# Rests in two pieces, an earlier layout of unit 1, mixes over the raw weights, and matmuls on zeros at two places

**Trace summary.** How to read it: one execution, slowest core, us unless ns; L and a number is a source line. 1 busy time by engine, 2 the same in 40 slices (tenths; PEclk the granted TensorE clock), 3 DMA queues, 4 the chain that set the end, 5 groups by cost and what they waited for, 6 DMA issues and landing times. The chain is left out here.

```text
span 385.2 us, 6028 instructions; the slowest of 8 cores (379.2 to 385.2 us)
## 1 busy us (share of the span) xinstructions
PE 352.5 (92%) x1714; PEld 237.6 (62%) x1714; DVE 234.9 (61%) x527; ACT 165.0 (43%) x330; POOL 265.6 (69%) x352
## 2 busy tenths in 40 slices
PE   7987899689999899999999999899997999988995
PEld 3756578355665656766666567576754665746762
DVE  3875770369566745685568457837766167774352
ACT  2531524244445245543644354425453255646351
POOL 7648629567878577877788678766796747592670
PEclk9998899999999899999999999989999799999999
DMA  7868109604920491029403930193029500000011
GB/s 196 227 145 194 45 10 221 128 2 113 214 58 0 106 222 30 2 65 216 102 4 72 218 67 0 25 225 81 2 82 222 108 1 2 1 0 0 2 44 65
DMA packets 18671, 33.89 MB, mean 88 GB/s; under 512 B 4048, under 2 KB 11216, under 8 KB 18640
## 3 DMA queue, kind: packets, MB, share of 16 engines
q1 hardware_dynamic: 17616, 32.28, 36.5%
q10 hardware_dynamic: 1024, 1.24, 1.4%
HBM read 7.22 MB, written 1.05 MB: 21 GB/s over the span
## 5 line engine op out<-in xcount | busy, mean ns | idle before, releaser
L1109 POOL TENSOR_TENSOR acc_sb<-acc_sb,p_sb 128x512 f32<-128x512 f32 (+3 forms) x154 | 149.2, 1001 | 24.4 <-PE y_ps L641 24.4
L836 ACT ACTIVATE p_sb<-st_ps 128x512 f32<-128x512 f32 (+3 forms) x160 | 72.6, 467 | 100.6 <-PE st_ps L628 87.1
L627 PE MATMUL st_ps<-q,k 128*128 128x512 f32 (+1 forms) x192 | 75.8, 395 | 7.3 <-ACT p_sb L836 5.8
L987 DVE CUSTOM_DVE_ANT_0 masked<-g_ps,mask_b 128x256 bf16<-128x256 f32 (+3 forms) x128 | 61.9, 501 | 29.4 <-PE g_ps L607 29.2
L607 PE MATMUL g_ps<-k,q 128*128 128x384 f32 (+3 forms) x192 | 65.3, 382 | 11.5 <-DVE far_max L987 3.3
L1096 POOL TENSOR_SCALAR_AFFINE_SELECT p_sb<-p_sb 128x128 f32<-128x128 f32 x112 | 37.4, 354 | 47.8 <-ACT p_sb L836 47.3
L628 PE MATMUL st_ps<-q,k 65*128 65x512 f32 (+1 forms) x192 | 67.4, 351 | 0.0
L641 PE MATMUL y_ps<-p_sb,v 128*64 128x512 f32 (+3 forms) x320 | 58.4, 478 | 1.4 <-POOL p_sb L1096 1.4
L607 PEld LDWEIGHTS g_ps<-k,q 128*128 128x128 f32 (+1 forms) x192 | 35.1, 190 | 38.1 <-issue 13.6
L991 DVE TENSOR_REDUCE far_low<-g_ps 128x1 f32<-128x384 f32 (+1 forms) x64 | 41.7, 652 | 22.3 <-PE g_ps L607 22.1
L627 PEld LDWEIGHTS st_ps<-q,k 128*128 128x128 f32 x192 | 36.5, 190 | 24.6 <-ACT p_sb L836 11.3
(11 more groups left out here) (108 smaller groups left out, 528.2 us busy)
## 6 DMA issues: line engine op xcount, KB each, us to landing
k<-parts SPq DMA_DIRECT2D x84, 128.0 KB, 4.0
q<-parts SPq DMA_DIRECT2D x28, 256.0 KB, 4.1
q<-parts SPq DMA_DIRECT2D x32, 128.0 KB, 3.9
w_raw<-wqk SPq DMA_DIRECT2D x7, 256.0 KB, 4.2
out_acc<-x SPq DMA_DIRECT2D x4, 256.0 KB, 5.4
wv_raw<-wv SPq DMA_DIRECT2D x4, 256.0 KB, 5.0
wo_sb<-wo SPq DMA_DIRECT2D x1, 1024.0 KB, 7.3
k<-parts SPq DMA_DIRECT2D x16, 64.0 KB, 2.9
```

What stands on the lines that cost most here:

```text
L627: mm(st, k1[s][:, h, P * j:P * j + P], q_sb[s][:, 0, h, q], start=True, stop=False)
L836: A(probs(e.n), st_ps[e.n % 2][:, c0:HALF], ACT.Exp, scale=SCALE).then_inc(S["exp_done"], 1)
L987: ins = nc.vector.tensor_tensor_reduce(out=masked[:, e.before("max_done") % 2, 0:width], in0=g[:, 0:width], in1=mask_b[:, HALF - width:HAL ...
L1109: tt(a, a, probs(e.n), ALU.add).then_inc(S["acc_done"], 1)
```

**Timings so far.**

| | us |
|---|---|
| Median of 3 runs (each) | 391.73 (391.73, 403.95, 388.61) |
| Time of the profiled execution | 387.24 |
| Its span, slowest of 8 cores (range) | 385.2 (379.2 to 385.2) |
| TensorE matmuls busy | 352.5 (92%) |
| VectorE busy | 234.9 (61%) |
| ScalarE busy | 165.0 (43%) |
| GpSimd busy | 265.6 (69%) |
| Mean granted TensorE clock of the profiled core | 0.973 |

**Reference program.**

```python
xn = layernorm(x)                                  # per row, no gain
q, k, v = heads(xn @ W_in.T + b_in)                # 16 heads of 64
q, k = rope(q), rope(k)
att = softmax(causal(q @ k.T / 8))
attn = merge(att @ v) @ W_out.T + b_out
xp = shift_down_one_row(xn)                        # zeros in row 0
xr, xk = mu_r * xn + (1 - mu_r) * xp, mu_k * xn + (1 - mu_k) * xp
ffn = sigmoid(xr @ W_r) * (relu(xk @ W_k) ** 2 @ W_v)
out = x + attn + ffn
```

**Modification.**

- `split` makes three events: `hi`, and the rest in two pieces (`c` = 0, 1), each one VectorE instruction over half the columns of what was one. In each unit the pieces stand at separate places of the order.
- The split of unit 1, half 0, stands in front of unit 0. Its half 1 stands behind steps 1 and 2, and the layout DMAs of unit 1 behind step 2 instead of step 3. They are issued with the rounded parts of both heads first. The split of unit 2, half 0, moves from behind step 6 to within step 7.
- The maxima of unit u+1 start at step 4 in every unit, in unit 0 too, where they started at step 6. For half 0 of unit 0 the rounded parts are made in two pieces, and the first layout DMAs (`near_operands`) start when the first of them is there.
- In the beginning, all eight near maxima of unit 0 stand ahead of `lo(1, 0)`, with four matmuls on zeros ahead of them, and five more ahead of unit 0; the weights of unit 2 are loaded and split ahead of unit 0.
- Weights of u+3 are loaded at step 4 instead of 9 and split at steps 8 and 9 instead of 10 and 11. The output projection of the unit before and the first projections of values move to step 1.
- The addition of the output bias (`xb`) is cut in four pieces. In the last unit, the maxima's row is issued from SyncE, and the second output projection and its store move behind the last sum.
- The feed-forward mixes are written over the raw weights instead of over v, and begin one step earlier in the first three of four parts.

```diff
@@ -108,7 +108,7 @@
 
 
 def split(half, u):
-    return [("hi", dict(half=half, u=u)), ("lo", dict(half=half, u=u))]
+    return [("hi", dict(half=half, u=u))] + [("lo", dict(half=half, u=u, c=c)) for c in range(2)]
 
 
 def far_row(u):
@@ -150,7 +150,7 @@
         at[2, "a"] += far_row(u)
         if nxt < NP:
             at[2, "a"] += [("operands", dict(u=nxt, part=1)), ("operands_rest", dict(u=nxt))]
-        at[0, "b"] += out_project(0, prev)
+        at[1, "a"] += out_project(0, prev)
         at[1, "b"] += visit(prev, 9, 10, 11) + visit(u, 0) + acc(prev, 9, 10, 11) + acc(u, 1)
         at[3, "b"] += row_sums(1, prev)
         at[2, "b"] += out_project(1, prev)
@@ -158,7 +158,7 @@
         at[7, "a"] += out_project(3, prev)
     else:
         at[1, "b"] += visit(u, 0) + acc(u, 1)
-    at[0, "b"] += v_first
+    at[1, "c"] += v_first
     at[8, "b"] += v_second
     at[3, "b"] += visit(u, 1, 2) + acc(u, 2, 3)
     at[6, "b"] += visit(u, 3, 4, 5) + acc(u, 5, 6)
@@ -166,29 +166,32 @@
     if after < NP:
         at[2, "a" if u else "c"] += project(0, 0, after)
         at[3, "a"] += project(0, 1, after) + turn(0, after)
-        at[6, "c"] += split(0, after)
+        at[(6, "c") if u else (7, "a")] += split(0, after)[:2]
         at[7, "b"] += project(1, 0, after)
         at[8, "a"] += project(1, 1, after) + turn(1, after)
-        at[10, "c"] += split(1, after)
+        at[7, "b"] += split(0, after)[2:]
+        at[9, "c"] += split(1, after)[:2]
+        at[10, "c"] += split(1, after)[2:]
     if third < NP:
-        at[9, "a"] += [("wload", dict(u=third))]
-        at[11, "c"] += [("whi", dict(u=third)), ("wlo", dict(u=third))]
+        at[4, "c"] += [("wload", dict(u=third))]
+        at[8, "c"] += [("whi", dict(u=third))]
+        at[9, "a"] += [("wlo", dict(u=third))]
     if u % 2 and third < NP:
         at[3, "c"] += [("wvload", dict(u=third))]
-        at[10, "c"] += [("wvhi", dict(u=third)), ("wvlo", dict(u=third))]
+        at[8, "c"] += [("wvhi", dict(u=third))]
+        at[9, "a"] += [("wvlo", dict(u=third))]
     if u == 0:
-        at[0, "c"] += [("wvhi", dict(u=2)), ("wvlo", dict(u=2)), ("whi", dict(u=2)), ("wlo", dict(u=2))]
-        at[1, "c"] += split(0, 1)
-        at[2, "c"] += split(1, 1)
+        at[1, "c"] += split(1, 1)[:1]
+        at[2, "c"] += split(1, 1)[1:]
         for s, first, count in ((0, 8, 5), (1, 13, 5), (2, 18, 6)):
             at[s, "a"] += maxima(0, first, count // 2)
             at[s, "b"] += maxima(0, first + count // 2, count - count // 2)
         for s in range(4):
             at[s + 2, "c"] += values(s, 2)
         at[3, "a"] = far_row(0) + at[3, "a"]
-        at[3, "c"] += [("operands", dict(u=1, part=h)) for h in range(2)] + [("operands_rest", dict(u=1))]
+        at[2, "c"] += [("operands", dict(u=1, part=h)) for h in range(2)] + [("operands_rest", dict(u=1))]
     if nxt < NP:
-        counts = (0, 0, 0, 0, 3, 3, 2, 2, 1, 3, 3, 3) if u else (0, 0, 0, 0, 0, 0, 3, 4, 1, 4, 4, 4)
+        counts = (0, 0, 0, 0, 4, 3, 2, 2, 2, 3, 2, 2)
         done = 0
         for s, count in enumerate(counts):
             mine = maxima(nxt, done, count)
@@ -200,20 +203,22 @@
     if u == 0:
         at[2, "c"] += [("spread", {})]
         at[3, "c"] += [("bo", {})]
-        at[4, "c"] += [("xb", {})]
+        for q, (s, place) in enumerate(((4, "c"), (5, "a"), (5, "b"), (5, "c"))):
+            at[s, place] += [("xb", dict(q=q))]
     if u == NP - 3:
+        at[11, "a"] += ffn(0, "xsum")
         at[11, "c"] += [("ffw", {})]
     if u == NP - 2:
-        for f, s in enumerate((0, 4, 8, 11)):
+        for f, s in ((1, 4), (2, 8), (3, 11)):
             at[s, "a"] += ffn(f, "xsum")
-    for f, first in enumerate((1, 7, 13, 17)):
-        for kind, part, behind, place in (("ffs", 1, 0, "a"), ("ffs", 0, 0, "b"), ("ffx", 1, 1, "a"), ("ffx", 0, 1, "c"), ("ffk", 0, 2, "b"),
+    for f, first in enumerate((0, 6, 12, 17)):
+        for kind, part, behind, place in (("ffs", 1, 0, "b"), ("ffs", 0, 0, "c"), ("ffx", 1, 1, "a"), ("ffx", 0, 1, "c"), ("ffk", 0, 2, "b"),
                                           ("ffr", 0, 3, "a"), ("ffe", 0, 4, "a"), ("ffd", 0, 4, "c"), ("ffg", 0, 5, "b"), ("ffv", 0, 6, "a")):
             s = first + behind - STEPS * (u - NP + 2)
             if 0 <= s < STEPS:
                 at[s, place] += [(kind, dict(f=f, part=part))]
     if u == NP - 1:
-        at[10, "c"] += out_project(0, u) + out_project(1, u) + [("store", dict(k=k)) for k in range(2)]
+        at[10, "c"] += out_project(0, u) + [("store", dict(k=0))]
     ev = []
     for s in range(STEPS):
         first, second = qk(u, s)
@@ -231,18 +236,19 @@
     ev += [("ln", dict(half=1)), ("wvhi", dict(u=0)), ("wvlo", dict(u=0)), ("whi", dict(u=1)), ("wlo", dict(u=1)), ("warm", dict(k=4))]
     ev += project(0, 0, 0) + project(0, 1, 0) + turn(0, 0)
     ev += [("xt", dict(half=1, c=c)) for c in range(CK)]
-    ev += values(0, 0) + hi(0, 0) + [("near_operands", {})] + values(1, 0) + lo(0, 0)
-    ev += [("near_rest", {}), ("wload", dict(u=2)), ("wvload", dict(u=2))]
+    ev += values(0, 0) + hi(0, 0) + [("wload", dict(u=2)), ("wvload", dict(u=2)), ("near_operands", {})] + values(1, 0) + lo(0, 0)
+    ev += [("near_rest", {})]
     ev += project(1, 0, 0) + project(1, 1, 0) + turn(1, 0) + project(0, 0, 1) + project(0, 1, 1)
     ev += turn(0, 1)[:1] + hi(1, 0) + turn(0, 1)[1:] + [("far_rounded", {})]
-    ev += maxima(0, 0, 4) + lo(1, 0) + maxima(0, 4, 4) + project(1, 0, 1) + [("mt", dict(far=0, u=0))] + [("far_rest", {}), ("far_operands", {})]
-    ev += project(1, 1, 1) + turn(1, 1) + values(2, 0) + values(3, 0)
+    ev += [("warm", dict(k=4))] + maxima(0, 0, 8) + lo(1, 0) + project(1, 0, 1) + [("mt", dict(far=0, u=0))] + [("far_rest", {}), ("far_operands", {})]
+    ev += project(1, 1, 1) + [("whi", dict(u=2))] + turn(1, 1) + [("wlo", dict(u=2))]
+    ev += values(2, 0) + values(3, 0) + split(0, 1) + [("wvhi", dict(u=2)), ("wvlo", dict(u=2)), ("warm", dict(k=5))]
     return ev
 
 
 def ending():
     u = NP - 1
-    return visit(u, 9, 10, 11) + [("last_sum", {})] + [("last_norm", dict(q=q)) for q in range(2)] + \
+    return visit(u, 9, 10, 11) + [("last_sum", {})] + out_project(1, u) + [("store", dict(k=1))] + [("last_norm", dict(q=q)) for q in range(2)] + \
         [e for k in (2, 3) for e in out_project(k, u) + [("store", dict(k=k))]]
 
 
@@ -263,6 +269,11 @@
 def by_scalar(f):
 
     return f["u"] == 1 and f["half"] == 0
+
+
+def row_by_sync(e):
+
+    return (e.u, e.far) == (0, 0) or e.u == NP - 1
 
 
 def signals(kind, f):
@@ -276,8 +287,8 @@
     elif kind in ("whi", "wlo"):
         s.update({"w_hi_ready" if kind == "whi" else "w_lo_ready": 1})
     s.update({
-        "hi": dict(hi_ready=1),
-        "lo": dict(lo_ready=1),
+        "hi": dict(hi_ready=1, hi_first=int(f.get("u") == 0 and f.get("half") == 0)),
+        "lo": dict(lo_ready=f.get("c", 0)),
         "operands": {"operands_second" if f.get("part") else "operands_first": 16 * Q_DMAS},
         "operands_rest": dict(operands_lo=16 * LO_DMAS),
         "near_operands": dict(near_hi=16 * 8),
@@ -439,7 +450,7 @@
         wr_sb, wk_sb, wvf_sb = (t.rearrange("p (c d) -> p c d", c=CK) for t in (cos_sb[:, 0:HALF], cos_sb[:, HALF:T], sin_sb[:, 0:HALF]))
         below = sin_sb[:, HALF:T]
         xT = rope[:, :, :].rearrange("p (c s) t -> p c (s t)", c=CK)
-        mixed = v_sb[0][:, 0:4, :].rearrange("p (m c) t -> p m c t", m=2)
+        mixed = (w_raw[:, :, :, :].rearrange("p c s t -> p c (s t)"), wv_raw[:, :, :])
         relu, gate = (v_sb[0][:, i:i + 2, :].rearrange("p t d -> p (t d)") for i in (4, 6))
 
         def turned_in(e):
@@ -491,9 +502,9 @@
                 eng.wait_ge(S["operands_second"], 16 * Q_DMAS * u)
                 eng.wait_ge(S["operands_lo"], 16 * LO_DMAS * u)
 
-        def lay_out_near(dma, h):
-
-            for part in range(2):
+        def lay_out_near(dma, part):
+
+            for h in range(2):
                 at = slice(32 * part, 32 * part + 32)
                 q_rows, k_rows = (slice(base + 32 * h, base + 32 * h + 32) for base in (0, KD))
                 q_part = parts[q_rows, part, 0:HALF].bitcast(F32).rearrange("p (o t) -> p o t", o=1).broadcast_to([32, 2, HALF])
...
@@ -747,9 +758,15 @@
             def do_hi(e):
                 if by_scalar(dict(u=e.u, half=e.half)):
                     act.wait_ge(S["turned_alone"], 6)
+                elif (e.u, e.half) == (0, 0):
+                    act.wait_ge(S["turned_first"], 1)
+                    A(parts[:, 0, 0:HALF], rope[:, 0, :], ACT.Copy).then_inc(S["hi_first"], 1)
+                    act.wait_ge(S["turned"], 1)
+                    A(parts[:, 1, 0:HALF], rope[:, 2, :], ACT.Copy).then_inc(S["hi_ready"], 1)
+                    return
                 else:
                     act.wait_ge(S["turned"], e.before("turned"))
-                if e.u == 0:
+                if e.u == 0 and e.half == 1:
```

(45 more changed lines are left out.)

**Effect.** The kernel now needs 4.0% less time.

| | before | after |
|---|---|---|
| Median | 393.81 us (4 runs) | 374.93 us (4 runs, 374.26 to 377.44) |
| Ratio, 95% interval | | 0.9603 (0.9543 to 0.9663) |
| Time of the profiled execution, us | 387.24 | 374.62 |
| Its span, slowest core, us | 385.2 | 372.9 |
| TensorE matmuls busy on that core, us | 352.5 | 343.8 |

The kernel became 4.0% faster, beyond the range that was forecast. In some executions the cores of one die show a lower granted clock and take longer; the medians here are over all executions, the ratios and the lengths of units leave those out. To see where the time went, I take the start of the first exponential of each unit in the timeline of ScalarE as the unit's start.

The account below looks back on a forecast made before the run. TensorE, busy for 352.5 of 385.2 us, was taken to set the time. Gains of 3 + 2 + 1.5 + 1.5 = 8 us, less about 0.5 for work put ahead of unit 0, gave 384 us, range 379 to 390.

Parts of the forecast that it names:

- The halved rests, smoother maxima and the projection moved into the ending: Over the later units, these three parts of the change together may give 1.5 us.
- The hole of 3 us in unit 0: In unit 0 TensorE idled 3.05 us; laying unit 1 out earlier and splitting unit 2 later should remove about 3 us.
- Two waits among the first maxima: Waits of 1.3 and 1.1 us at unit 0's far maxima and the first maxima; 2 us of them to be won.
- The clock from 30 to 50 us: Granted clock 0.83 there, a loss of at most 3.4 us; fewer gaps and the zeros may return 1.5 us.
- the work placed ahead of unit 0: Split of unit 1 and weights of unit 2, now ahead of unit 0: a cost of about 0.5 us.
- The way to the other side: Early work delays unit 0 some 5 us, earlier weights and mixes add waits per unit: 396 us; slower by over 2%: 0.04.

**Why the prediction fell short.**

The prediction was 384 us with a range of 379 to 390, and the kernel takes 374.9. The direction was right; the gain was twice as large as forecast.

**The main cause.** The gain comes from the order of the jobs at the turn of each unit: seven instead of nine maxima of the next unit in steps 9 to 11, and the output projection of the unit before and the first projections of values in step 1 instead of step 0. With these edits alone in the kernel before, the ratio to it was 0.971 (382.85 us), and with them alone undone in the changed kernel 0.986 (387.04 us), against 0.960 for the whole change. Before, VectorE was held by a rest (2.62 us in one row), TensorE got no free bank for its next maximum, and idled 1.29 us; in the next 4 us the granted clock was 0.61. With the order alone changed, the long rest still stood there, the waits for a bank fell to one of 0.3 us in units 1 to 5 of core 3, and the clock stayed at 1.00. How it works is my reading of the order: fewer maxima stand at the turn, and the output projection, which also needs a bank and VectorE, comes behind them, so that TensorE has scores to compute while VectorE catches up. In the changed kernel unit 2 went from 42.0 to 37.4 us on core 2: 2.0 us of it is idle time, 1.7 us the clock, and 0.9 us busy time that the clock does not explain.

**"The halved rests, smoother maxima and the projection moved into the ending may give 1.5 over the later units."** This is the step that failed. Units 1 to 5 gave 10.6 us on core 2 and 7.3 us on the core where they gave least. The smoother maxima were in the sentence, but their size was a guess, and the output projection and values at each turn had no term at all. The 2.3 us of idle time in unit 2 were to be seen in the trace of the kernel before, and one gap of 1.29 us there is followed by 4 us at a clock of 0.61, another 0.39 x 4 = 1.6 us. The prediction drew its waits only from rows up to 80 us. The halved rests, named first, brought nothing: with whole ones put back the kernel took 372.8 us, and unit 0, which takes 45.6 to 49.1 us over the cores in the changed kernel, took 44.2 to 45.8 us. The new ending is about 1 us shorter (unit 7 and what follows took 51.6 or 51.7 us on three cores, against 52.6 to 52.8 us on all eight before), but on the five other cores the granted clock fell to half once in the middle of unit 7, and it took 53.0 to 53.7 us.

**The hole of 3 us in unit 0, to be closed by laying unit 1 out a step earlier and splitting unit 2 later.** Right in place and about right in size: unit 0 went from 51.0 to 47.5 us on core 2. But the steps that were named are not what closed most of it. With the split and layout of unit 1 put back late, TensorE waited 1.2 us on a near maximum and not 3.05 us, unit 0 took 2.1 us more on average of four cores, and the kernel some 3.3 us more. Which part of the change took away the rest of the hole stays open, so the size came out in part by luck. Nor did the hole close wholly: TensorE waits 1.7 us on a rotation (rope) there.

**Two waits among the first maxima, 2 of 2.4 us.** Missed. The wait of 1.1 us on a near maximum went down to 0.2 us, but the one on a far maximum grew from 1.3 to 2.0 us, as the rests of unit 1, now ahead of unit 0, took 2.73 us for a pair just before it. With whole rests this wait was 0.7 to 1.5 us over the cores.

**The clock from 30 to 50 us, 1.5 us back.** About right on core 2: 0.83 and 0.83 became 1.00 and 0.83, which is 0.17 x 10 = 1.7 us at most. Which part did it, the zeros or the closed gaps, was not tried. The start of unit 0 hardly moved (39.2 to 38.6 us on core 2, 38.6 to 39.3 us on core 6), so the work placed ahead of unit 0, for which the prediction took off 0.5 us, about used up what was won there.

**The way to the other side, 396 us.** It named new waits from early weights. Putting the weights back changed the ratio by 0.003, within the intervals, so they neither cost nor give much.

**What the new order costs.** In unit 6 it takes back a part of the gain, which neither the prediction nor its sum had. With the order put back, unit 6 took 41.7 us over the cores; in the changed kernel it takes 42.7 to 44.4 us, and TensorE's wait for the far maxima of unit 7 in it is 2.7 us instead of 1.5 us on core 2. The old counts in unit 6 alone, with the new ones in units 1 to 5, might by these numbers win up to 2.7 us more; this is an estimate and was not tried.

**Not tried:** the zeros, the output bias in four pieces, the mixes over the raw weights and the earlier feed-forward. The order in the kernel before (2.9 percentage points) and the layout of unit 1 (0.8 points) would account for 3.7 of the 4.0 points if they simply add, and each of these differences carries an uncertainty of 0.6 points or more.

**What to carry to other kernels.**

Where one engine runs ahead through a small ring of buffers, look at the turn between two stages for a long instruction of the engine that frees the ring, and move work that does not need the ring between the jobs that do; here this was worth more than cutting the long instruction. On a TensorE that is over 90% busy, count a gap of a microsecond together with the granted clock in the windows right behind it. Read the waits of one unit in the steady part as closely as the conspicuous hole at the start, since whatever is there counts once for each unit.

**What the runs showed of the hardware.**

The clock often fell behind gaps of 1.3 us, which I had not priced, but not always. With only the maxima's counts put back, core 3 shows both. TensorE waited 1.36 us for a bank before 199.91 us and 1.33 us before 240.56 us, and was busy for 2.53 and 2.57 of 4 us around them. Behind the first the granted clock was 0.57, behind the second 1.00:

```profile
198.00:202.00 4.00, 2.53 (x12) 1.59 (x10) 4.00 (x6) 1.07 (x4) 4.00 (x4) 1.00 0.00 0
202.00:206.00 4.00, 3.58 (x11) 3.07 (x11) 2.89 (x10) 1.06 (x3) 1.84 (x7) 0.57 0.62 146
...
239.00:243.00 4.00, 2.57 (x11) 1.56 (x11) 4.00 (x9) 1.35 (x4) 3.68 (x7) 1.00 0.01 2
243.00:247.00 4.00, 4.00 (x27) 2.57 (x25) 3.63 (x11) 1.18 (x3) 2.27 (x6) 1.00 0.86 197
```

What decides between the two, these runs don't show. With the order alone changed in the kernel before, the gaps at the turns into units 2 and 4 were 1.02 to 1.05 us, and the clock stayed at 1.00 behind them on all eight cores.

Matmuls of 256 columns in one row started 0.21 us apart in the slow stretch (131.36, 131.57 and 131.79 us in the kernel before) and 0.12 us apart in the fast one (127.63, 127.75 and 127.87 us in the changed kernel), so a stretch at 0.61 or 0.57 is mostly at 1.2 GHz, with a part at 2.4 GHz. The Trainium skill, page "TensorE: Matmul & The Clock Gate", section "Part 1: The HAM clock gate", says that this gate passes either half of the clock, 1.2 GHz, or all of it, 2.4 GHz, and by that rule the trace agrees here. A third value, 0.81, stood in other stretches: with the weights' splits put back, core 0 had it from 64 to 71 us.

Halving a VectorE instruction did not halve its time. A rest over 128x1024 took 1.77 us on average and its half 1.04 us, and single rests went from 1.22 to 2.62 us for the same size in the kernel before. The difference lies in what GpSimd was doing. Rests that overlapped no GpSimd instruction took 1.21 to 1.23 us, in every case on the eight cores of the kernel before and of the one with whole rests. A rest that began while GpSimd was adding exponentials ended 1.08 or 1.09 us after that addition had ended: this holds for all 72 rests of the kernel with whole rests that overlapped one addition and the next, though they took 1.37 to 2.08 us themselves. One of them on core 2, with the addition before it and the one behind it:

```profile
107.97 1.28 POOL L1128 TENSOR_TENSOR acc_sb<-acc_sb,p_sb 128x512 f32<-128x512 f32 x1
108.25 2.07 DVE L966 TENSOR_TENSOR parts<-rope,parts 128x1024 fp32r<-128x1024 f32 x1
109.20 2.28 POOL L1128 TENSOR_TENSOR acc_sb<-acc_sb,p_sb 128x512 f32<-128x512 f32 x1
```

By these rounded rows the first addition ends at 109.25 us and the rest at 110.32 us, 1.07 us later, and the second addition takes 2.28 instead of 1.28 us. The rest of 2.62 us in the kernel before, at 125.74 us on core 2, ran beside a row of GpSimd instructions that had begun at 123.01 us. The Trainium skill, page "SBUF — State Buffer", section "Who interferes with whom", says that a VectorE instruction with two inputs in SBUF contends with a GpSimd instruction that reads SBUF, and that the port pair they share is an exclusive lock. The trace agrees: the rest does its work only when the addition has ended, and the next addition takes 1.00 us longer. A half that starts beside an addition pays the same wait as a whole (1.54 us at 107.27 us in the changed kernel, where 0.99 us of the addition was left), so two halves can pay it twice. No run took the additions away.
